# Values ahead of queries and keys in the projection stages of a two-layer attention kernel

### What is the reference?

```python
# layer 0
qkv = gn(x) @ W_qkv + b_qkv
qkv_na, qkv_self = qkv[..., :3*C//2], qkv[..., 3*C//2:]
# na: each token attends to a clipped 7x7 window, with a bias table rpb
# self: softmax(q*scale @ k.T) @ v over all 2304 tokens
x = x + concat([na(qkv_na), self(qkv_self)]) @ W_proj + b_proj
# layer 1
q, k, v = gn(x) @ Wq, gn(x) @ Wk, gn(x) @ Wv
att = q @ k.T / sqrt(64) + bias_t + bias_p      # causal in the column index
x = x + (softmax(att) @ v) @ Wo
```

### What does the change do?

In all three kinds of projection the values' products come ahead of the queries and keys, and ScalarE and VectorE take them in that order too. In an na projection the sync queue waits for the values first, stores and gathers them, and then waits for the query/key banks. It issues the stacking copies of head 0 only; those of head 1 are issued first thing in the attention stage. In self and causal projections the queue's code is as it was.

```diff
 @block.sync
             def proj(kind, b, g):
                 gi = group_index(kind, b, g)
+                if kind == "na":
+                    hold(sp, s_pe, (gi + 1) * NV)
+                    sp.dma_start(v_d..., Pb...).then_inc(s_vs, 16)
+                    hold(sp, s_vs, (b * G0 + g + 1) * 16)
+                    for cw in range(CW):
+                        for r in range(BR):
+                            sp.dma_start(Vb[...], src).then_inc(s_vb, 16)
                 hold(sp, s_lo, (gi + 1) * (2 * NCH))
...
                 else:
-                    for j in range(2):
-                        stack(j, g * H0 + j)
-
-                    hold(sp, s_pe, (gi + 1) * NV)
-                    sp.dma_start(v_d..., Pb...).then_inc(s_vs, 16)
-                    hold(sp, s_vs, (b * G0 + g + 1) * 16)
-                    (the twelve gathers of Vb)
+                    stack(0, g * H0)
...
             def na(b, g):
+                stack(1, g * H0 + 1)
                 weights(g + 1)
 @block.tensor
             def proj(kind, b, g):
                 pe.wait_ge(s_w, gi * 16 + 16)
-                (12 banks of queries and keys, 4 products of 384 columns each)
-                (5 banks of values, 72 products of 128 columns)
+                (5 banks of values, 72 products of 128 columns)
+                (12 banks of queries and keys, 4 products of 384 columns each)
 @block.scalar, @block.vector
             def proj(kind, b, g):
-                (queries and keys), (values)
+                (values), (queries and keys)
```

More of the change, by code:

```diff
@@ L576, in proj @@
                 gi = group_index(kind, b, g)
+                if kind == "na":
+                    hold(sp, s_pe, (gi + 1) * NV)
+                    sp.dma_start(v_d.rearrange("(t p) n -> p t n", p=P),
+                                 Pb[:, 0:T].rearrange("p (t n) -> p t n", n=P)).then_inc(s_vs, 16)
+                    hold(sp, s_vs, (b * G0 + g + 1) * 16)
+                    for cw in range(CW):
+                        for r in range(BR):
+                            src = bass.AP(v_d.tensor, (r * HW + COL0[cw]) * P,
+                                          [[P, BW], [BR * HW * P, NB], [1, P]])
+                            sp.dma_start(Vb[r * BW:(r + 1) * BW, cw * NB:(cw + 1) * NB, :], src)\
+                                .then_inc(s_vb, 16)
                 hold(sp, s_lo, (gi + 1) * (2 * NCH))
@@ L593, in proj @@
                 else:
-                    for j in range(2):
-                        stack(j, g * H0 + j)
-                    hold(sp, s_pe, (gi + 1) * NV)
-                    sp.dma_start(v_d.rearrange("(t p) n -> p t n", p=P),
-                                 Pb[:, 0:T].rearrange("p (t n) -> p t n", n=P)).then_inc(s_vs, 16)
-                    hold(sp, s_vs, (b * G0 + g + 1) * 16)
[L601 to L606, removed]
+                    stack(0, g * H0)
             def stack(j, h):
@@ L740, in proj @@
                 pe.wait_ge(s_w, gi * 16 + 16)
+                v0 = gi * NV
+                for n, (t0, w) in enumerate(V_BANKS):
+                    if n >= 2:
+                        pe.wait_ge(s_pe, v0 + (n - 1))
+                    bank = SC[:, (3 + n % 2) * 512:(4 + n % 2) * 512]
+                    for i in range(w):
+                        t = t0 + i
+                        for k in range(KC):
+                            last = mm(bank[:, i * P:(i + 1) * P], XN[:, k, t * P:(t + 1) * P], Wg[:, k, 2 * P:3 * P],
+                                      start=(k == 0 and i == 0), stop=(k == KC - 1))
+                    last.then_inc(s_pv, 1)
                 for c in range(NCH):
@@ L752, in proj @@
                         last.then_inc(s_pq, 1)
[L753 to L763, removed]
             def na(b, g):
@@ L1022, in proj @@
                 gi = group_index(kind, b, g)
+                v0 = gi * NV
+                for n, (t0, w) in enumerate(V_BANKS):
+                    if kind == "self":
+                        act.wait_ge(s_pv, v0 + (n + 1))
+                        hi, lo, src = v_split(n, t0, w)
+                        nc.scalar.activation(hi, src, ACT.Copy).then_inc(s_vh, 1)
+                        continue
+                    if n % 2:
+                        continue
+                    act.wait_ge(s_pv, v0 + (n + 1))
+                    if n:
+                        act.wait_ge(s_pe, v0 + n)
+                    nc.scalar.activation(*v_copy(kind, n, t0, w), ACT.Copy).then_inc(s_pe, 1)
                 for n in range(2 * NCH):
@@ L1041, in proj @@
                     nc.scalar.activation(dst, src, ACT.Identity, bias=bias).then_inc(s_hi, 1)
[L1042 to L1054, removed]
             def na(b, g):
@@ L1250, in proj @@
                     bias_operand(nc.vector, g, 0)
+                v0 = gi * NV
+                for n, (t0, w) in enumerate(V_BANKS):
+                    if kind == "self":
+                        dve.wait_ge(s_vh, (b * G0 + g) * NV + (n + 1))
+                        hi, lo, src = v_split(n, t0, w)
+                        nc.vector.tensor_tensor(lo, src, hi.bitcast(F32), ALU.subtract).then_inc(s_pe, 1)
+                        continue
+                    if n % 2 == 0:
+                        continue
+                    dve.wait_ge(s_pv, v0 + (n + 1))
+                    dve.wait_ge(s_pe, v0 + n)
+                    nc.vector.tensor_copy(*v_copy(kind, n, t0, w)).then_inc(s_pe, 1)
                 for n in range(2 * NCH):
@@ L1271, in proj @@
                     ins.then_inc(s_lo, 1)
[L1272 to L1283, removed]
             def na(b, g):
```

### Where does the old version spend its time?

How to read it: one execution, slowest core, us unless ns; L and a number is a source line. 1 busy time by engine, 2 the same in 40 slices (tenths; PEclk the granted TensorE clock), 3 DMA queues, 4 the chain that set the end, 5 groups by cost and what they waited for, 6 DMA issues and landing times.

```text
span 5993.0 us, 90436 instructions
## 1 busy us (share of the span) xinstructions
PE 5169.3 (86%) x27200; PEld 3761.9 (63%) x27200; DVE 3179.9 (53%) x7498; ACT 2823.9 (47%) x4878; POOL 1530.7 (26%) x1200
## 2 busy tenths in 40 slices
PE   4778887888889999999959788787888899999998
PEld 3766555555557676767738755555555676767676
DVE  3546997799533232323225469968994332323232
ACT  1544666466514343434316546655664243434342
POOL 0323666466300000000003336655662000000000
PEclk8889999999989898999979899999999898989899
DMA  3340000100020101010152410001001201010101
GB/s 123 82 93 23 15 14 5 25 15 14 25 85 1 38 1 38 1 38 1 29 153 47 94 24 15 14 6 25 20 8 60 49 1 38 1 38 1 38 1 64
DMA packets 87876, 204.21 MB, mean 34 GB/s; under 512 B 13640, under 2 KB 60616, under 8 KB 76112
## 3 DMA queue, kind: packets, MB, share of 16 engines
q1 hardware_dynamic: 87376, 198.20, 13.2%
HBM read 59.44 MB, written 34.91 MB: 16 GB/s over the span
## 4 chain that ended last, share of the span: by engine, by line
PE 63%; DVE 17%; issue 9%; SPq 4%; ACT 3%; DVEq 1%; DMA 1%; POOL 1%; POOLq 0%; ACTq 0%
PE SC L704 35%; PE OV L704 15%; DVE cmax L1350 7%; PE TP L936 6%; DVE QS L1366 5%; PE TP L704 3%; PE TP L803 2%; SPq L591 1%; DVE MM L1360 1%; ACT PHI L1095 1%; ACT Pb L1095 1%; SPq L588 1%; DVE QS L1335 1%; SPq L614 1%; SPq L612 1%
## 5 line engine op out<-in xcount | busy, mean ns | idle before, releaser
L1493 POOL TENSOR_TENSOR QS<-Pb,PHI 128x576 fp32r<-128x576 f32 x864 | 1242.1, 1439 | 929.6 <-ACT PHI L1095 916.2
L1389 DVE TENSOR_REDUCE cmax<-SC 128x1 f32<-128x512 f32 (+7 forms) x848 | 503.9, 594 | 997.7 <-PE SC L704 997.6
L1095 ACT ACTIVATE Pb<-SC 128x768 f32<-128x768 f32 x864 | 701.8, 812 | 668.4 <-PE SC L704 665.5
L704 PE MATMUL SC<-KST,QS 128*128 128x512 f32 (+10 forms) x1868 | 818.7, 441 | 177.7 <-SPq L422 117.1
L704 PE MATMUL OV<-VC,PT 128*128 128x129 f32 (+2 forms) x5856 | 839.6, 282 | 1.8 <-DVE YT L1403 0.2
L704 PEld LDWEIGHTS OV<-VC,PT 128*128 128x128 f32 (+2 forms) x5856 | 760.7, 194 | 40.0 <-DVE YT L1403 5.9
L1112 ACT ACTIVATE Pb<-SC,nmax 128x512 f32<-128x512 f32 (+7 forms) x848 | 507.4, 608 | 538.8 <-PE TP L936 416.4
L1119 ACT ACTIVATE PT<-TP 128x512 f32<-128x512 f32 (+2 forms) x848 | 455.3, 539 | 572.4 <-PE OV L704 494.9
L1095 ACT ACTIVATE PHI<-SC 128x768 fp32r<-128x768 f32 x864 | 697.7, 808 | 0.0
L1366 DVE TENSOR_TENSOR QS<-Pb,PHI 128x192 fp32r<-128x192 f32 x864 | 635.0, 736 | 37.1 <-ACT PHI L1095 27.8
L1442 POOL TENSOR_SCALAR Wg<-Wg 128x512 f32<-128x512 f32 x16 | 23.9, 1492 | 2214.0 <-DVEq L422 2200.5
(11 more groups left out here) (130 smaller groups left out, 6959.3 us busy)
## 6 DMA issues: line engine op xcount, KB each, us to landing
KST<-KH SPq DMA_DIRECT2D x64, 288.0 KB, 4.8
res<-res_d SPq DMA_DIRECT2D x96, 192.0 KB, 2.3
QS<-QH SPq DMA_DIRECT2D x32, 576.0 KB, 10.3
KST<-KL SPq DMA_DIRECT2D x48, 288.0 KB, 5.1
Wg<-in_wgrp SPq DMA_DIRECT2D x17, 768.0 KB, 7.6
YT<-in_x SPq DMA_DIRECT2D x6, 1536.0 KB, 10.7
res_d<-XN SPq DMA_DIRECT2D x6, 1536.0 KB, 5.7
QS<-QH SPq DMA_DIRECT2D x32, 288.0 KB, 5.5
```

The source lines that it names most:

```text
L704: return nc.tensor.matmul(*args, skip_group_check=True, **kw)
L1095: nc.scalar.activation(dst.rearrange("p (k n) -> p k n", k=2), src, ACT.Exp)\
L1389: nc.vector.tensor_reduce(cmax[:, m + c:m + c + 1], SC[:, o:o + L1_CHUNKS[n % NT][c][1]], AX.X, ALU.max).then_inc(c_cm, 1)
L1493: nc.gpsimd.tensor_tensor(PLO[:, n % 3, LD:2 * CH], Pb[:, o + LD:o + 2 * CH], PHI[:, n % 3, LD:2 * CH].bitcast(F32), ALU.subtract)\
```

### How fast was the old version?

| what | value |
|---|---|
| time, median of 3 | 6007.91 us (5997.26 to 6014.7) |
| profiled execution, span | 5993.0 us |
| TensorE matmul busy | 5169.3 us, 86% |
| VectorE busy | 3179.9 us, 53% |
| ScalarE busy | 2823.9 us, 47% |
| GpSimd busy | 1530.7 us, 26% |
| hardware DMA queue, share of 16 engines | 13.2% |

### What did the forecast say?

What follows the last query/key bank was taken to bound the sixteen projection stages, since the values' products now delay that bank. 6008 + 130 + 50 - 26 = 6162 us, predicted as 6160 us, range 6105 to 6185.

### What happened to the run time?

New time over old: 1.027, so slower.

The kernel after takes 6168.07 us (median of 3, 6167.23 to 6173.44) against 6007.91 us; the ratio is 1.027, with a 95% interval from 1.0252 to 1.0289. Slower was forecast, at 6160 us. The profiled execution of after has a span of 6166.2 us, 173.2 us more than the 5993.0 us of before.

A forecast was written before the change was run, and what follows sets the result against it.

The forecast's parts named there:

- Causal, +130 us forecast: Eight causal projections: last query/key bank comes 16.2 us later and nothing hides the copy issues; +16.3 us a stage, +130 us.
- Self, +50 us forecast: Four self projections: fifteen copy issues lose the values' cover and end near 542.2; +12.5 us a stage, +50 us.
- Neighbourhood, -26 us forecast: Four neighbourhood projections: store and gathers fit under query/key products, nine issues follow; -6.5 us a stage, -26 us.
- The clock, forecast to cost little: Causal and self stages: TensorE's clock is already 0.50 after short pauses, so a longer pause costs little; no size given.
- The rival reading: Causal stage starts: half clock (some 34 us) runs from the pause; 8 us a stage back, 64 us; faster: 0.03.
- The copies, forecast to go at the same pace: Causal projections: the eight copies, issued in 16.4 us before, keep that pace with nothing hiding them; +16.3 us a stage.
- The other half of that rival: Copies without values' traffic issue at 0.6 us: saves 11.6 us a causal stage, 5 us in others; faster: 0.03.

### Why was the prediction right, and what gave each term?

The time, 6168 us, lies in the forecast range (6105 to 6185) and 8 us from the forecast 6160. The mechanism that was forecast, copies that lose their cover, is the one that the runs show.

**The cause.** The change is slower because the values' products stood beside the copies that the sync queue issues after the last query/key bank, and now they stand ahead of that bank. In the kernel before, a causal projection spent 16.24 us on the values' products while the copies were issued in 16.4 us, and TensorE stood still for 2.7 us; after, it stands still for 18.7 us. The proof is the kernel before with one wait added, which holds the copies of self and causal until the values are done and reorders nothing: 6172.7 us against 6005.7 us. With the change kept only in the neighbourhood projections the kernel took 5974.7 us.

**Causal, +130 us forecast.** The step was that the two stretches of 16 us hide each other and would come one behind the other in eight stages. Measured: +128.9 us from first product to first scores, nearly all of it standing still ahead of the scores (21.4 us in eight stages before, 150.0 us after).

**Self, +50 us forecast.** The step was that fifteen issues of 11.5 us lose their cover in four stages. Measured: +50.8 us, the pause growing from 1.5 to 13.9 us.

**Neighbourhood, -26 us forecast.** The step was that store and gathers go under the query/key products, that nine issues stay, and that their landing then sets the start, 6.5 us earlier a stage (its own times, 178.25 and 171.5, give 6.75). Measured: the scores start 8.0 us earlier a stage, and the attention stage, for which nothing was forecast, gives 2.1 us of it back, -5.9 us a stage and -23.5 us in all. That the term came out near is partly luck: the two misses have opposite signs. What the forecast left unsaid is which half of the change pays. The kernel before with the second head's copies moved, and nothing else, took 5976.9 us, 29 us faster, as fast as move and new order together (31 us). Ahead of the barrier, the nine issues were the costly part; the early round trip adds no gain that these runs resolve. The new order with all eighteen issues left ahead of the barrier was not run. An estimate from the two traces: the last bank is ready 50.3 us after the stage's first product (109.61 to 159.87 in the trace of after), eighteen issues took 23.6 us, so the scores could start after 73.8 us at the soonest, and before they started after 73.0 us. In the trace of the kernel with the moved copies alone the scores start still earlier, but the gathers land late and the first product with the gathered values waits 2.3 us for them.

**The clock, forecast to cost little.** The rival reading was that the half clock at the start of a causal stage runs from the pause, so that a longer pause would use it up and give back 8 us a stage. It fell. The windows of the first causal scores (us, busy of TensorE, its weight loads, VectorE, ScalarE, GpSimd, granted clock, DMA share, GB/s), before:

```profile
1744.00:1778.00 34.00, 32.99 (x86) 20.88 (x87) 10.92 (x30) 7.92 (x17) 4.30 (x1) 0.50 0.26 64
```

and after:

```profile
1780.00:1815.00 35.00, 34.30 (x91) 22.00 (x91) 10.93 (x30) 8.83 (x18) 4.30 (x1) 0.50 0.24 60
```

After 2.7 us of pause TensorE worked for 34 us at 0.50 of its clock (1.2 GHz), and after 18.7 us of pause again for 35 us. The longer pause did not shorten the half clock. It came with a slightly longer one, as the next 2 us show, before and then after:

```profile
1778.00:1780.00 2.00, 2.00 (x12) 1.50 (x12) 0.45 (x2) 1.39 (x3) 0.00 (x0) 0.97 0.00 0
```

```profile
1815.00:1817.00 2.00, 2.00 (x10) 1.50 (x10) 0.65 (x3) 0.49 (x1) 0.00 (x0) 0.83 0.00 0
```

Worked out from these rows, with 0.50 and 1.00 as the two levels, the full clock (2.4 GHz) was back 33.7 us behind the first scores before and 35.6 us behind them after. Leaving out one stage, the causal stretches behind the scores grew by 0.6 us each. That one stage is the fifth causal one, where the kernel before had its full clock back after some 21 us; before and after:

```profile
4713.00:4734.00 21.00, 20.61 (x51) 12.49 (x51) 6.23 (x17) 5.49 (x12) 4.30 (x1) 0.51 0.43 104
4734.00:4748.00 14.00, 13.19 (x66) 8.89 (x66) 6.33 (x19) 5.18 (x10) 0.00 (x0) 1.00 0.00 0
```

```profile
4832.00:4853.00 21.00, 21.00 (x52) 12.79 (x52) 6.51 (x17) 5.49 (x12) 4.30 (x1) 0.50 0.40 97
4853.00:4867.00 14.00, 13.38 (x41) 9.26 (x41) 4.40 (x14) 3.34 (x6) 0.00 (x0) 0.50 0.00 0
```

That stretch took 253.6 us before and 259.5 us after. Why the clock came back early there stays open. For self the forecast read the clock as already at 0.50 after the short pause. It was not quite: the first 5 us of the scores ran at 0.73 before, and at 0.50 from the start after.

```profile
530.00:535.00 5.00, 3.58 (x7) 1.64 (x7) 3.74 (x10) 0.00 (x0) 0.00 (x0) 0.73 0.44 157
```

```profile
536.00:559.00 23.00, 18.43 (x38) 9.78 (x38) 17.07 (x39) 4.66 (x7) 4.24 (x3) 0.50 0.21 59
```

The slip is worth little: the four stretches behind the scores of self grew by 2.3 us in all.

**The copies, forecast to go at the same pace.** The other half of that rival was that the copies, free of the values' traffic, would issue at 0.6 us each. (It gave them 5 us of saving in a self stage too; fifteen issues of 0.6 us instead of 11.5 us would save 2.5 us.) In causal they took 16.4 us as before. The window of the copies before, with the values' products beside them, and after, with all compute engines at rest:

```profile
1727.00:1743.00 16.00, 14.66 (x132) 14.47 (x130) 1.39 (x2) 1.58 (x3) 0.00 (x0) 1.00 0.96 198
```

```profile
1763.00:1779.00 16.00, 0.00 (x0) 0.00 (x0) 0.00 (x0) 0.00 (x0) 0.00 (x0) 0.55 0.97 200
```

The DMA engines were 96% and 97% busy and moved 198 and 200 GB/s. The Trainium skill, page "SBUF — State Buffer", in its opening note, says that the engines and the DMA reach SBUF over separate ports and can't contend; the trace agrees, with these two rates.

**What was mis-sized.** None of the three terms by more than 3 us over all its stages: they sum to +154 us, and the traces show +128.9 + 50.8 - 23.5 = +156 us. The measured medians differ by 160 us. That the total agrees to 8 us is partly luck as well: the traces have 17 us more outside the three terms (5.9 us of it from that one causal stage), and the traced execution of before was 13 us faster against its median than that of after.

### What carries over to other kernels?

Before work is moved to the front of a stage, ask what it covered at the back: where the queries and keys have a chain behind them (low parts, copies, barrier) and the values have none, the values belong last, and the same copies cost 2.7 us of standing still in that order and 18.7 us in the other. Ahead of a barrier, find out whether the issues or the transfers take the time before cutting their number: with half of the causal copies moved behind it the changed kernel took 6140.7 us instead of 6168.1, 27 us less, where counting issues promised 79. The Trainium skill, page "DMA: Bandwidth & Descriptors", section "Rules for kernel authors", gives the general form: issue the DMA early, compute, and wait late. These runs bear it out with the 2.7 and 18.7 us above.

### What did the runs show of the hardware?

- TensorE kept the half clock for 34 to 35 us of nearly full work (busy 97 to 98%) at the start of the causal scores, whether it had paused for 2.7 or 18.7 us; in one of the eight causal stages of the kernel before it was back at 1.00 after some 21 us. In a neighbourhood stage, after 24 us of pause, it was back at 1.00 within some 10 us of work. The cause of these differences was not pursued.
- One DMA issue on the sync queue took about 0.5 us when nothing was under way and 2.3 to 2.7 us once copies of 576 KB kept the DMA engines 97% busy. Moving one such copy at the 200 GB/s of that window takes 2.9 us, an estimate; that an issue then waits for transfers ahead of it fits these figures, but was not tested by itself.
- Stretches that a change doesn't touch differed by 4 us (start of the kernel) and, through the clock, by 6 us (one causal stage) between executions, and the four self attention stages by 17 us in all, so single stages should be compared over all their repeats.
